# Stacks of queries and keys in blocks of 256 tokens, one store per part, two-tile chunks and another order of the work

**Trace summary.** One profiled execution on the slowest core, in us unless ns is written; L12 is line 12 of the kernel. 1 busy time (PEld: TensorE's weight loads), 2 busy tenths in 40 slices (PEclk: granted clock), 3 DMA queues, 4 the chain that ended last, 5 costly groups with the idle time before them and its releaser, 6 DMA issues.

```text
span 669.3 us, 12585 instructions; the slowest of 8 cores (658.6 to 669.3 us)
## 1 busy us (share of the span) xinstructions
PE 593.3 (89%) x4808; PEld 290.9 (43%) x4808; DVE 456.8 (68%) x1122; ACT 401.5 (60%) x721; POOL 141.1 (21%) x383
## 2 busy tenths in 40 slices
PE   3679799999999998899899999989996999999955
PEld 3465334564454553442222223333432455545644
DVE  4248669889978538869599999886611876854344
ACT  3324556686768782557566786667785386545721
POOL 6324312203115204002010110120210354100010
PEclk9555979999989996889898999998997899965979
DMA  8672800000001630502300000000037314000000
GB/s 201 150 133 60 133 2 3 3 2 3 1 2 29 116 48 13 84 2 46 51 2 1 3 3 2 2 2 2 3 84 91 57 28 64 3 1 1 10 1 8
DMA packets 37320, 24.25 MB, mean 36 GB/s; under 512 B 6588, under 2 KB 36524, under 8 KB 37036
## 3 DMA queue, kind: packets, MB, share of 16 engines
q1 hardware_dynamic: 37260, 23.45, 19.6%
HBM read 14.10 MB, written 8.91 MB: 34 GB/s over the span
## 4 chain that ended last, share of the span: by engine, by line
PE 67%; DVE 14%; ACT 7%; DMA 5%; SPq 2%; issue 2%; POOL 2%; POOLq 0%; DVEq 0%; ACTq 0%
PE PS L844 17%; PE PS L823 14%; PE PS L800 10%; PE PS L947 10%; DVE NM L1092 9%; PE PS L780 4%; ACT EXPS L975 3%; PE PS L803 3%; PE PS L956 3%; DMA QS<-scratch_parts 3%; PE PS L867 2%; SPq L1466 1%; DMA QS<-CTS 1%; PE PS L813 1%; PE PS L914 1%
## 5 line engine op out<-in xcount | busy, mean ns | idle before, releaser
L975 ACT ACTIVATE EXPS<-PS 128x512 f32<-128x512 f32 x496 | 277.7, 600 | 147.9 <-PE PS L823 144.0
L1092 DVE TENSOR_REDUCE NM<-PS 128x1 f32<-128x512 f32 (+1 forms) x544 | 314.4, 632 | 48.3 <-PE PS L800 24.1
L823 PE MATMUL PS<-QS,KS 64*128 64x256 bf16 (+2 forms) x992 | 195.0, 286 | 18.6 <-ACT EXPS L975 7.1
L800 PE MATMUL PS<-KS,QS 64*128 64x512 bf16 (+1 forms) x544 | 170.7, 396 | 11.1 <-DMA QS<-scratch_parts 6.4
L844 PE MATMUL PS<-EXPS,V 128*32 128x256 f32 (+2 forms) x1984 | 164.9, 409 | 0.8 <-ACT EXPS L975 0.8
L823 PEld LDWEIGHTS PS<-QS,KS 64*128 64x128 bf16 x992 | 65.3, 97 | 158.6 <-issue 57.7
L947 PE MATMUL PS<-HID,W 128*128 128x256 f32 x228 | 72.6, 465 | 6.6 <-ACT HID L1060 4.0
L800 PEld LDWEIGHTS PS<-KS,QS 64*128 64x128 bf16 x544 | 45.7, 98 | 52.4 <-DVE NM L1092 16.7
L844 PEld LDWEIGHTS PS<-EXPS,V 128*32 128x32 f32 x1984 | 41.0, 111 | 51.4 <-issue 40.7
L1365 POOL TENSOR_SCALAR_AFFINE_SELECT EXPS<-EXPS 128x512 f32<-128x512 f32 x48 | 30.5, 637 | 138.1 <-ACT EXPS L975 116.9
L1379 POOL CAST CT<-NM 128x8 bf16<-128x8 f32 (+2 forms) x44 | 8.4, 191 | 232.8 <-DVE NM L1103 132.2
(11 more groups left out here) (116 smaller groups left out, 455.2 us busy)
## 6 DMA issues: line engine op xcount, KB each, us to landing
KS<-scratch_parts SPq DMA_DIRECT2D x16, 192.0 KB, 4.3
scratch_parts<-PARTS SPq DMA_DIRECT2D x30, 96.0 KB, 2.3
QS<-scratch_parts SPq DMA_DIRECT2D x14, 192.0 KB, 5.3
scratch_parts<-PARTS SPq DMA_DIRECT2D x36, 64.0 KB, 2.1
W<-weights SPq DMA_DIRECT2D x1, 2050.0 KB, 15.3
QS<-query_rows SPq DMA_DIRECT2D x6, 256.0 KB, 9.5
KS<-scratch_parts SPq DMA_DIRECT2D x4, 384.0 KB, 9.1
scratch_parts<-PARTS SPq DMA_DIRECT2D x6, 192.0 KB, 2.9
```

The source lines that it names most:

```text
L800: last = pe.matmul(to[:, 0:hi - lo], QS[rows_of(g), l % 2, place(g, j), a * P:(a + 1) * P], KS[rows_of(g), l % 2, place(g, j), lo:hi], sta ...
L823: last = pe.matmul(to[:, k * n * P:(k + 1) * n * P], KS[rows_of(g), l % 2, place(g, j + k), kt * P:(kt + 1) * P], QS[rows_of(g), l % 2, pl ...
L975: act.activation(exps(l, u, g, kt)[:, j:j + many, :], ring_bank(s, many * n).rearrange("p (j n) -> p j n", j=many), ACT.Exp).then_inc(sm[" ...
L1092: dve.tensor_reduce(NM[:, i % 2, (lo - k0 * P) // BANK, a - a0, j:j + 1], ring_bank(s, hi - lo), AXX, ALU.max, negate=True).then_inc(sm["v ...
```

**Starting point.**

- time, median of 3 runs: 674.9 us (674.18 to 681.34)
- the profiled execution, its own time: 671.03 us
- its span on the slowest core (core 2): 669.3 us
- spans of all cores: 658.6 to 669.3 us
- mean granted TensorE clock of that core: 0.890
- busy: TensorE, VectorE, ScalarE, GpSimd: 593.3, 456.8, 401.5, 141.1 us
- DMA: 37320 packets, 24.25 MB; 36524 of them under 2 KB
- table loads of ScalarE: 19, 24.4 us

**Reference program.**

```python
x = x + 0.5 * _L0_ffn_ref(_layernorm(x), ...)     # layer 0
x = x + _L0_attn_ref(_layernorm(x), ...)          # layer 1
x = x + 0.5 * _L0_ffn_ref(_layernorm(x), ...)     # layer 2

def _L0_ffn_ref(x, ...):
    h = _rms(x, n1_w)
    q, k, v = _rms(heads(wq), qn_w), _rms(heads(wk), kn_w), heads(wv)
    attn = softmax(where(causal, einsum('bhqd,bhkd->bhqk', q, k) * HD ** -0.5, -inf))
    ao = (attn @ v) @ wo.T ;  ao[:, :, :32] = 0 ;  x = x + ao
    xf = _rms(x, n2_w)
    # four experts on every token, weighted by the top two of a softmax over xf @ gate_w.T
    o0 = gelu(xf @ e0_up.T) @ e0_down.T
    o1 = silu(xf @ e1_w1.T) * (xf @ e1_w2.T) @ e1_down.T
    o2 = gelu(gelu(gelu(xf @ e2_l1.T) @ e2_l2.T) @ e2_l3.T) @ e2_l4.T
    o3 = gelu(gelu(xf @ e3_down.T) @ e3_up.T) @ e3_out.T
    return x + sum of wts[:, e] * o_e (its first 32 columns set to zero)

def _L0_attn_ref(x, Wq, Wk, Wv, Wo):               # 16 query heads, 4 key heads, no mask
    attn = softmax(einsum('bhqd,bhkd->bhqk', q, k) * HD ** -0.5 + slopes * (key - query))
    return (attn @ v) @ Wo
```

**Change tried.** Both stacks are laid out in blocks of 256 tokens (128 for the queries of layer 2) with the heads inside a block, so that a chunk's stack is one run in each row. The order of the parts is such that each part's places in the stack lie evenly spaced, and each part of queries or keys is stored with one transfer as soon as it is there; before, six transfers waited for the last part. Additive rows come ready repeated from the host. The chunk of four tiles in layer 0's preparation and the one in layer 1's output become two of two tiles. The planner gets other durations and urgencies, urgencies for the preparation and the completion of each layer, and a reluctance to switch TensorE between value products and other work.

```diff
-QPART = (0, 0, 0, 1, 1, 2)
-KPART = (0, 1, 2, 0, 1, 0)
+QPART = (0, 0, 0, 1, 2, 1)
+KPART = (2, 1, 0, 0, 0, 1)
...
+def slots_of(w, part):
+    of = [s for s, p in enumerate((QPART, KPART)[w]) if p == part]
+    return slice(of[0], of[-1] + 1, of[1] - of[0] if len(of) > 1 else 1), len(of)
...
+Q_TOKENS = (PAIR, PAIR, P)
+QUERY_TILES = (T, T, PAIRS)
...
-DONE = {0: [(0, 2), (2, 2), (4, 2), (6, 2)], 1: [(0, 4), (4, 2), (6, 2)], 2: [(0, 2), (2, 2)]}
-PREP = {0: [(0, 2), (2, 2), (4, 4)], 1: DONE[0], 2: DONE[1]}
+DONE = {0: [(0, 2), (2, 2), (4, 2), (6, 2)], 1: [(0, 2), (2, 2), (4, 2), (6, 2)], 2: [(0, 2), (2, 2)]}
+PREP = {0: DONE[0], 1: DONE[0], 2: DONE[1]}
...
-RELUCTANCE = 3.0
+RELUCTANCE = 14.1
+PREP_URGENCY = [106.2, 44.8, 0.0]
+DONE_URGENCY = [9.2, -29.8, 15.8]
+SWITCH_RELUCTANCE = 7.3
...
     for op in way:
         way[op] += URGENCY.get(op[1][0], 0.0)
+        if op[1][0][0:2] == "p_" or op[1][0] == "stack":
+            way[op] += PREP_URGENCY[op[1][1]]
+        elif op[1][0][0:2] == "m_":
+            way[op] += DONE_URGENCY[op[1][1]]
...
-            op = max(can, key=lambda o: way[o] - RELUCTANCE * other[o])
-            load_us = TABLE_US * other[op]
+            turns = {o: e == "t" and (o[1][0] == "values") != valued for o in can}
+            op = max(can, key=lambda o: way[o] - RELUCTANCE * other[o] - SWITCH_RELUCTANCE * turns[o])
+            load_us = TABLE_US * other[op] + (FROM_VALUES if valued else TO_VALUES) * turns[op]
...
-        QS = sb("QS", [P, 2, H // 2, S], BF16)
-        KS = sb("KS", [P, 2, H // 2, S], BF16)
+        QS = sb("QS", [P, 2, H // 2 * S], BF16)
+        KS = sb("KS", [P, 2, H // 2 * S], BF16)
...
+        def stack(tensor, rows, l, lo, n):
+            wide = Q_TOKENS[l] if tensor is QS else PAIR
+            blocks = tensor[rows, l % 2, :].rearrange("p (c m t) -> p c m t", m=H // 2, t=wide)
+            return blocks[:, lo * P // wide:max((lo + n) * P // wide, lo * P // wide + 1)], wide
...
                     elif s[0] == "p_store":
-                        _, l, c, w = s
+                        _, l, c, w, part = s
                         n = made(l, c, w)[1] * P
-                        sp.wait_ge(sm["g_parts"], nth["g", ("p_split", l, c, w, 3)])
-                        at = 0
-                        for part, times in ((0, 3), (1, 2), (2, 1)):
-                            for e in range(2):
-                                side = slice(HROWS * e, HROWS * (e + 1))
-                                parts = PARTS[side, w, 0:times, 0:n]
-                                if w == 0:
-                                    parts = PARTS[side, w, part, 0:n].unsqueeze(1).to_broadcast([HROWS, times, n])
-                                sp.dma_start(SCR[l, c, w][e, at:at + times].rearrange("s p t -> p s t"), parts)\
-                                    .then_inc(sm[f"d_scratch{l}{c}"], 16)
-                            at += times
+                        if part == 2:
+                            sp.wait_ge(sm["g_parts"], nth["g", ("p_split", l, c, w, 3)])
+                        else:
+                            sp.wait_ge(sm["s_split"], nth["s", ("p_split", l, c, w, 2 * part)])
+                        slots, times = slots_of(w, part)
+                        sp.dma_start(SCR[l, c, w][slots].rearrange("s p t -> p s t"),
+                                     PARTS[:, w, part, 0:n].unsqueeze(1).to_broadcast([P, times, n]))\
+                            .then_inc(sm[f"d_scratch{l}{c}"], 16)
                     elif s[0] == "stack":
...
                             for w in (1, 0):
                                 lo, n = made(l, c, w)
-                                to = (QS, KS)[w]
-                                sp.dma_start(to[at:at + EXTRA, l % 2, :, lo * P:(lo + n) * P],
-                                             SCR[l, c, w][e].rearrange("s (d m) t -> (s d) m t", d=HD)).then_inc(done, 16)
+                                to = stack((QS, KS)[w], slice(at, at + EXTRA), l, lo, n)[0]
+                                sp.dma_start(to.rearrange("p c m t -> p (c m t)"),
+                                             SCR[l, c, w].rearrange("s (e d m) t -> e d s (m t)", e=2, d=HD)[e]).then_inc(done, 16)
                     elif s[0] == "turn":
...
-                        sp.dma_start(QS[at:at + rows, l % 2, places(g), a0 * P:(a0 + na) * P],
-                                     CTS[0:4 * rows, i % 2, 0:na * P]).then_inc(sm[f"d_max{i % 2}"], 16)
+                        blocks, wide = stack(QS, slice(at, at + rows), l, a0, na)
+                        for b in range(na * P // wide):
+                            sp.dma_start(blocks[:, b, places(g), :], CTS[0:4 * rows, i % 2, b * wide:(b + 1) * wide])\
+                                .then_inc(sm[f"d_max{i % 2}"], 16)
```

More of the change, by code:

```diff
@@ L37 @@
 PAIRS = T // 2
+PAIR = 2 * P
 LAYERS = 3
@@ L117, in additive_rows @@
                 query[2, MASK_ROW + i, :, i * P:(i + 1) * P] = 1.0
-    return key, query[:, :, ROWS_HEADS, :]
+    key = np.repeat(key.reshape(NEXTRA, T // 2, 1, PAIR), H // 2, axis=2).reshape(NEXTRA, H // 2 * S)
+    query = query[:, :, ROWS_HEADS, :].reshape(LAYERS, NEXTRA, 2, H // 2, S)
+    rows = np.zeros((LAYERS, 2, NEXTRA, H // 2 * S), np.float32)
+    for l in range(LAYERS):
+        wide = Q_TOKENS[l]
+        blocks = query[l, ..., 0:QUERY_TILES[l] * P].reshape(NEXTRA, 2, H // 2, -1, wide).transpose(1, 0, 3, 2, 4)
+        rows[l, ..., 0:QUERY_TILES[l] * P * H // 2] = blocks.reshape(2, NEXTRA, -1)
+    return key, rows
 def columns(parts):
@@ L262 @@
          "rows01", "w_late", "keys10", "keys11", "rows10", "rows11"]
[L264 to L298, removed]
+URGENCY = {'diag': -132.2,
+           'draw': -90.7,
+           'evac': -101.5,
+           'load': 23.0,
+           'm_ao': 77.8,
+           'm_aturn': 120.8,
+           'm_down': 14.9,
+           'm_gate': 14.2,
+           'm_gelu': 3.1,
+           'm_logits': -34.6,
+           'm_norm': 94.7,
+           'm_out': 71.7,
+           'm_rexp': 25.9,
+           'm_rms': 23.5,
+           'm_route': -100.4,
+           'm_square': 150.2,
+           'm_u': 28.7,
+           'm_up': -3.3,
+           'm_x': 103.6,
+           'm_yturn': -12.4,
+           'max': 1.4,
+           'ones': -32.3,
+           'out': 21.7,
+           'p_norm': 100.3,
+           'p_qk': 12.2,
+           'p_root': -171.6,
+           'p_split': -116.2,
+           'p_spread': 22.4,
+           'p_square': -121.4,
+           'p_stats': 7.9,
+           'p_store': 86.5,
+           'p_sum': 22.6,
+           'p_turn': 52.1,
+           'p_v': 11.9,
+           'rescale': -114.1,
+           'score': 45.8,
+           'split': 95.5,
+           'stack': 27.4,
+           'turn': 42.7,
+           'values': -5.3,
+           'w_early': 61.5,
+           'w_late': -71.6}
@@ L301 @@
 TABLE = {"score": "exp", "m_rexp": "exp", "rescale": "exp", "m_up": "exp", "m_gelu": "gelu", "p_root": "sqrt"}
 TABLE_US = 1.28
-RELUCTANCE = 3.0
+RELUCTANCE = 14.1
+PREP_URGENCY = [106.2, 44.8, 0.0]
+DONE_URGENCY = [9.2, -29.8, 15.8]
+SWITCH_RELUCTANCE = 7.3
 DMA_US = 2.2
-LANDING = {("load", "x0"): 5.0, ("load", "x1"): 5.0, ("load", "x2"): 9.0, ("load", "w_early"): 7.0, ("load", "heads"): 7.0,
+LANDING = {("load", "x0"): 3.5, ("load", "x1"): 4.0, ("load", "x2"): 4.5, ("load", "x3"): 5.0, ("load", "w_early"): 4.0, ("load", "heads"): 4.0,
@@ L306 @@
            ("load", "keys00"): 7.0, ("load", "keys01"): 7.0, ("load", "rows00"): 7.0, ("load", "rows01"): 7.0,
            ("load", "w_late"): 15.0, ("load", "keys10"): 12.0, ("load", "keys11"): 12.0, ("load", "rows10"): 12.0,
-           ("load", "rows11"): 12.0, ("p_store",): 2.4, ("stack",): 4.0}
-ISSUE_US = 0.6
+           ("load", "rows11"): 12.0, ("p_store",): 2.4, ("stack",): 2.5}
+ISSUE_US = 0.65
+TO_VALUES = 0.09
+FROM_VALUES = 0.12
 SIGNAL = 0.2
@@ L334, in all_steps @@
         step(("load", name), ("d", ISSUE_US, []))
-    step(("draw",), ("g", 2.5, []))
+    step(("draw",), ("g", 4.5, []))
     step(("ones",), ("v", 0.8, []))
     step(("w_early",), ("v", 0.4, [("d", ("load", n)) for n in ("vectors", "w_early")]))
-    step(("w_late",), ("v", 0.75, [("d", ("load", n)) for n in ("vectors", "w_late")]))
+    step(("w_late",), ("v", 0.97, [("d", ("load", n)) for n in ("vectors", "w_late")]))
     late = ("v", ("w_late",))
@@ L359, in all_steps @@
         pre = [("v", 0.1, maxed)] if two_banks(l, u) or part is not None else []
-        step(split, *pre, ("g", 1.15, maxed + [("t", ("turn",) + SEQ[i - 1])] * (i > 0)))
+        step(split, *pre, ("g", 1.25, maxed + [("t", ("turn",) + SEQ[i - 1])] * (i > 0)))
         back = [("t", s) for s in last_scores(l, u - 1, g)] if part == 1 else []
-        step(("turn", l, u, g), ("t", 0.06 * na, [("g", split)]),
+        step(("turn", l, u, g), ("t", 0.1 + 0.055 * na, [("g", split)]),
              ("v", 0.07 + 0.07 * na, [("d", ("turn",) + two)] if two else []),
-             ("d", ISSUE_US, back))
```

(52 more changed lines are left out.)

35 lines of the change are left out of this document (17 added, 18 removed).

**After the run.** The kernel now needs 6.0% less time.

| | before | after |
|---|---|---|
| time, median | 675.0 us (674.18 to 681.34) | 642.36 us (633.7 to 647.75) |
| ratio | | 0.9403, 95% interval 0.9242 to 0.9565 |
| profiled execution, its own time | 671.03 us | 633.7 us |
| its span on the slowest core | 669.3 us | 632.0 us |
| TensorE busy, and the rest of the span | 593.3 us, 76.0 us | 575.3 us, 56.7 us |

The kernel is faster by 5 to 6%. The ratio leaves out two of the four executions of the kernel after, of 645.56 and 647.75 us, in which one or two cores took 644 to 646 us and the others at most 633 us; by the plain medians the ratio is 0.952.

What follows compares the result with a forecast made beforehand. It took TensorE to bound most of the kernel, and transfers the start and preparations through scratch memory; savings of 18, 5 and perhaps 4 us, 27 us in all, gave 648 us, range 627 to 669.

Steps and rivals of the forecast that it cites:

- The time and the direction: Whole kernel: 648 us, faster than before; chances 0.82 faster by over 1%, 0.10 within 1%, 0.08 slower by over 1%.
- the three terms of its sum: Expected savings: 18 us from transfer waits, 5 us of TensorE's early idle time, 4 us from earlier preparations and fewer table loads.
- Three transfer waits of the chain: A maximum's transfer at 75.8 us, stacks at 321.4 and 503.7 us: 26.5 us together, 18 us expected back.
- 5 us of TensorE's idle time at the start: Between 17 and 50 us, 5 of the 11 us in which TensorE stood idle were expected back.
- 4 us from the order and fewer table loads: Placing preparations earlier and fewer ScalarE table loads (19, 24.4 us before) were to give perhaps 4 us.
- The strongest way to the other side: Preparations ahead of attention hold TensorE and ScalarE; twelve chunks at about 3 us outweigh transfers: 684 us; slower by over 1%: 0.08.
- Stack rows in one run and halved four-tile chunks: Stack transfers: one run per row and two-tile chunks, against four-tile key stacks landing in 9.1 us; no separate saving given.

**Why the prediction was right in its time and wrong in its sum.**

**The main cause.** The gain comes from the new order of the steps together with the single store per part, and from neither alone. As ratios to the kernel before, with the two-tile chunks in each: old order and old transfers 0.9965, old order and new transfers 0.9928, new order and old transfers 1.0313, both 0.9403. Of the transfers it is the stores: with each store cut in two under the new order, the ratio was 0.9995, all of the gain lost; with the stacks laid out by head again it was 0.9324, none lost. The ratio of the kernel after is 0.952 by the plain medians; the comparison stands with that too.

**How the stores act.** One queue issues every transfer in a fixed order. Six stores of a chunk were issued in 3.2 us, the same bytes in twelve in 8.5 us; stack loads and the maxima's transfers stand behind them. TensorE's matmuls waited directly for those two kinds of transfer 5.2 us in the kernel after, 21.6 us (17.0 and 4.6) with the stores cut in two, 40.5 us (25.4 and 15.1) with all old transfers under the new order; its idle time, span less busy, was 56.7, 72.5 (665.6 less 593.1) and 91.5 us (694.0 less 602.5). Of the 33.6 us between the first two of these spans (632.0 and 665.6 us) 15.8 us are idle time and the rest is busy time, 17.8 us more for the same 4816 matmuls, and the granted clock goes with it: in the last two layers it was 0.99 from 450 to 600 us after, and 0.86 from 450 to 637 us with the stores cut in two. How much of the 17.8 us the clock costs is not separated. What it can cost on one core, the kernel before shows: the same 466 matmuls of its last attention unit took 49.9 us on core 2 at a granted clock of 0.69 and 37.9 us on core 7 at 0.95, in one execution. On the stores, the Trainium skill's page "DMA: Bandwidth & Descriptors", section "Rules for kernel authors", says of two transfers to disjoint halves of the partitions: "Use one 128-partition transfer"; this trace agrees, with 3.2 us against 8.5 us of issuing for a chunk. The page puts the rule down to the two halves sharing the same 16 engines; what was measured here is the time to issue.

**What the order gives.** With the single stores it is worth the step from 0.9928 to 0.9403, about 35 us (28 us by the medians, 670.35 and 642.36), and the traces of the kernel before and after show where the time went, in the last two layers: the end of layer 0 came at 300.4 us where it had come at 299.0 us, and the end of attention at 597 us where it had been 637 us. At the end of layer 1 TensorE stayed fed and its clock stayed up: 46.6 us for 506 matmuls at a clock of 1.00 where 489 had taken 60.8 us at 0.87. In the last attention unit of layer 2 the slowest core won another 17.0 us, and 12 of these are the low clock of core 2 named above.

Point by point:

- *The time and the direction* (648 us, faster) held: 642.4 us. That the time came out is luck, since none of the three terms of its sum did.
- *Three transfer waits of the chain, 26.5 us, two thirds of them back by shorter transfers: 18 us.* This step failed. TensorE's matmuls waited for stacks and maxima only 11.5 us in the kernel before, and removing the waits under the old order hardly moved the end: with the new transfers and the old order they waited 0.8 us, and the kernel took 670.35 us, 2 us less than with the chunks alone, a difference within the two intervals; the median core gained 10 us (664.4 to 654.8 us), and the slowest 2 us (670.7 to 668.6 us). In the kernel after, four stack waits with 20.3 us in sum are still on the chain. On the slowest core the worth of the transfers shows only under the new order, and it is the issuing of stores, which the sum had no term for, and not the landing of stacks.
- *5 us of TensorE's idle time at the start.* Wrong in sign: between 17 and 50 us it stood idle 14 us, not 11. The new order takes the statistics of later chunks ahead of the first chunk's roots, and so holds VectorE until their tokens land, twice for more than 6 us. The first attention output came at 76 us instead of 66 us; with the new transfers under the old order it came at 63 to 67 us, by core, so the delay belongs to the order.
- *4 us from the order and fewer table loads.* Mis-sized by far: the order gave about 35 us beside the single stores. Table loads gave nothing. The 19 with 24.4 us are those of one line, the exponentials, before and after; all lines together have 40 with 51.3 us before and 40 with 51.4 us after.
- *The strongest way to the other side, 684 us, by preparations that hold the engines until their input comes.* With the old transfers under the new order the kernel did take 694.61 us, but another wait grew there than the one named. TensorE's two long kinds of wait for the steps of a preparation were 20.4 us there (11.7 and 8.7) and 19.7 us in the kernel after (11.9 and 7.8). What had grown was its wait for stacks and maxima behind the stores, from 5.2 to 40.5 us.
- *Stack rows in one run and halved four-tile chunks* were named as part of the gain. Neither is shown to be: the ratio was 0.9324 without the layout, and 0.9965 (0.9927 to 1.0004) with the chunks alone.

Still open: which of the planner's urgencies carry the order. With the lists by layer at zero the kernel took 694.38 us, but they were set together with the others. What it is worth that a store goes as soon as its part is there was not tried alone: it is one of the things that lie between the stores cut in two (0.9995) and all old transfers (1.0313) under the new order. Nor is the number of stores separated from what each costs: cut in two, their count doubled and the time to issue one rose too.

**What to carry to other kernels.**

Count the transfers on a queue and the time that it takes to issue them, as for an engine: what stands behind a burst in a fixed order pays for the whole burst. A wait on the chain is not worth its length until a run has taken it away; here three waits of 26.5 us in sum were worth about 2 us to the slowest core under the old order, and 10 us to the median one. When a change has an order and a cost that the order leans on, test the square of the two, since each alone can be nothing or worse.

**What the runs showed of the hardware that was not expected.**

A store from 64 partitions took longer to issue than one from all 128. The queue's own rows (count, then minimum, median and maximum of the time to issue one, in ns), after and then with each store cut in two:

```profile
L1513 SPq DMA_DIRECT2D scratch_parts<-PARTS x72: 332/385/1005, 27.2 to 536.0; - x72
```

```profile
L1515 SPq DMA_DIRECT2D scratch_parts<-PARTS x144: 519/608/1692, 26.9 to 565.8; - x144
```

By the medians that is 28 us (72 times 385 ns) against 88 us (144 times 608 ns) of issuing. The 120 stores of the kernel before, each from 64 partitions, have a median of 611 ns. For issuing from several engines the Trainium skill, page "DMA: Bandwidth & Descriptors", section "Issuing engines are not separate DMA queues", calls the time that it takes to initiate a DMA "usually small relative to the DMA itself". For one of those stores it was 0.61 us, against 2.1 us from issue to landing, both medians; but a chunk's twelve on one queue took 8.5 us to issue, four times what one needs to land. The measurement decides.

Longer runs did not make the stack loads quicker to issue either. After (one run in each row), then with the stacks laid out by head (eight runs):

```profile
L1531 SPq DMA_DIRECT2D QS<-scratch_parts x24: 643/656/692, 33.4 to 541.0; - x24
```

```profile
L1518 SPq DMA_DIRECT2D QS<-scratch_parts x24: 460/470/1985, 32.8 to 539.6; - x24
```

A low clock at the start, last, cost nothing that shows. In the kernel after, two cores ran from 40 to 60 us at either level of the clock, core 0 and then core 2:

```profile
40.00:60.00 20.00, 19.47 (x131) 14.09 (x131) 14.45 (x39) 6.36 (x13) 6.87 (x21) 1.00 0.34 98
```

```profile
40.00:60.00 20.00, 20.00 (x132) 14.60 (x127) 14.45 (x39) 6.92 (x13) 7.30 (x23) 0.50 0.30 86
```

At half the clock core 2 began 132 matmuls there, where core 0 began 131. Its first attention output started at 72.1 us, core 0's at 75.9 us, and the two spans are 630.7 and 632.0 us. So a busy TensorE at a low clock does not prove that the clock sets the pace; in the last attention unit of the kernel before, 49.9 us on one core against 37.9 us on another, it did.
